# Fourier layers, inverse transform: two steps at a time, channel products of both and then the products along y of both

**Trace summary.** How to read it: one execution, slowest core, us unless ns; L and a number is a source line. 1 busy time by engine, 2 the same in 40 slices (tenths; PEclk the granted TensorE clock), 3 DMA queues, 4 the chain that set the end, 5 groups by cost and what they waited for, 6 DMA issues and landing times. The chain is left out here.

```text
span 2867.2 us, 64739 instructions
## 1 busy us (share of the span) xinstructions
PE 2090.3 (73%) x27717; PEld 1579.8 (55%) x27717; DVE 1610.3 (56%) x3353; ACT 1102.9 (38%) x1872; POOL 138.8 (5%) x83
## 2 busy tenths in 40 slices
PE   5499778978898789908866677675666666634997
PEld 3366656665666666206654555554555555524775
DVE  7356666666666656123355544546666666654344
ACT  6346664575557655612322232232111111111343
POOL 7000000000000000010010000001000000013000
PEclk8799899988898889957778898897777777765898
DMA  3200000000000000030000000000000000000001
GB/s 130 76 1 3 3 2 35 3 3 2 35 2 3 3 2 2 1 62 0 0 0 1 0 0 0 0 0 1 1 0 0 0 0 0 0 0 0 0 0 22
DMA packets 20576, 28.06 MB, mean 10 GB/s; under 512 B 16689, under 2 KB 18738, under 8 KB 19317
## 3 DMA queue, kind: packets, MB, share of 16 engines
q1 hardware_dynamic: 20408, 25.55, 3.2%
HBM read 23.45 MB, written 2.10 MB: 9 GB/s over the span
## 5 line engine op out<-in xcount | busy, mean ns | idle before, releaser
L569 ACT ACTIVATE fno_V<-ps,fno_wb_col 128x512 f32<-128x512 f32 x256 | 164.2, 687 | 211.9 <-DVE fno_XS L517 211.9
L517 DVE BATCH_NORM_STATS2 fno_XS<-ps 128x6 f32<-128x512 f32 x256 | 165.8, 690 | 132.6 <-PE ps L469 132.6
L317 DVE COPY fno_stage<-ps 128x512 f32<-128x512 f32 x200 | 137.8, 691 | 133.0 <-PE ps L224 128.2
L285 ACT ACTIVATE fno_XS<-ps 32x288 f32<-32x288 f32 x256 | 172.1, 672 | 45.8 <-PE ps L252 37.2
L282 DVE COPY fno_XS<-ps 32x288 f32<-32x288 f32 x256 | 172.4, 673 | 27.9 <-PE ps L252 17.9
L469 PEld LDWEIGHTS ps<-fno_iy,fno_XS 48*128 48x128 f32 x2048 | 124.2, 187 | 104.5 <-issue 104.5
L291 ACT ACTIVATE fno_V<-fno_V,fno_agg 128x512 f32<-128x512 f32 x192 | 148.2, 807 | 4.1 <-DVE fno_agg L553 2.6
L469 PE MATMUL ps<-fno_iy,fno_XS 48*128 48x128 f32 x2048 | 148.7, 285 | 0.0
L466 PE MATMUL ps<-fno_V,fno_conv 64*64 64x512 f32 x1024 | 140.4, 619 | 0.6
L224 PE MATMUL ps<-fno_ident,fno_V 128*128 128x128 f32 x768 | 134.8, 304 | 0.0
L235 PE MATMUL ps<-fno_fy,fno_stage 128*32 128x48 f32 x6400 | 117.2, 219 | 13.4 <-DVE fno_stage L317 7.2
(11 more groups left out here) (369 smaller groups left out, 4517.8 us busy)
## 6 DMA issues: line engine op xcount, KB each, us to landing
fno_W<-in_modes SPq DMA_DIRECT2D x4, 2304.0 KB, 8.8
fno_V<-in_zero SPq DMA_DIRECT2D x2, 2800.0 KB
out<-H SPq DMA_DIRECT2D x6, 256.0 KB, 4.5
H<-in_txt SPq DMA_DIRECT2D x4, 256.0 KB, 5.3
fno_V<-in_zero SPq DMA_DIRECT2D x2, 400.0 KB
fno_V<-in_grid SPq DMA_DIRECT2D x2, 336.0 KB
fno_XS<-in_x SPq DMA_DIRECT2D x1, 512.0 KB
fno_V<-in_lifts SPq DMA_DIRECT2D x1, 512.0 KB
```

Of the source, the lines that this page charges most:

```text
L285: return nc.scalar.activation(dst, src, ACT.Copy)
L317: nc.vector.tensor_copy(VB[t % 3].rearrange("p t n -> p (t n)"), ps[:, t % 3, :]).then_inc(s_vb, 1)
L517: nc.vector.bn_stats(stats[:, unit(p, s, e), :], ps[:, 4 + 2 * (s % 2) + e, :]).then_inc(s_st, 1)
L569: act.activation(V[:, 2 * p + e, 512 * s:512 * (s + 1)], ps[:, 4 + 2 * (s % 2) + e, :], ACT.Identity, bias=wb_col[:]).then_inc(s_vw, 1)
```

**Starting point.**

| | before |
|---|---|
| median of 3 runs | 2862.82 us (2858.74 to 2864.35) |
| the profiled execution's own time | 2869.09 us |
| its span | 2867.2 us |
| TensorE busy, share of the span | 2090.3 us, 73% |
| VectorE busy | 1610.3 us, 56% |
| ScalarE busy | 1102.9 us, 38% |
| 155 to 253 us (first inverse stage): TensorE / VectorE / ScalarE busy | 96.80 / 63.79 / 48.88 of 98.00 us |
| granted TensorE clock in that stretch | 1.00 |

**Reference program.**

```python
def _fourier_layer(v, W1, W2):
    x_ft = jnp.fft.rfft2(v)
    out1 = jnp.einsum('bixy,ioxy->boxy', x_ft[:, :, :M1, :M2], W1)
    out2 = jnp.einsum('bixy,ioxy->boxy', x_ft[:, :, -M1:, :M2], W2)
    ...                                   # the rest of out_ft is zero
    return jnp.fft.irfft2(out_ft, s=(Sx, Sy))

for i in range(4):
    x1 = _fourier_layer(v, W1, W2)
    x2 = jnp.einsum('bcxy,cd->bdxy', v, w_w[i]) + w_b[i][None, :, None, None]
    v = x1 + x2
    mean = jnp.mean(v, axis=(0, 2, 3), keepdims=True)
    var = jnp.var(v, axis=(0, 2, 3), keepdims=True)
    v = (v - mean) * jax.lax.rsqrt(var + BN_EPS)
    v = v * bn_g[i][None, :, None, None] + bn_b[i][None, :, None, None]
    if i < 3:
        v = jax.nn.relu(v)
```

**Modification.** The function that makes one step is split in two: `channels` (with the wait for the banks) and `along_y` (with the wait for `G2`). For each even step the loop now issues the channel products of steps s and s+1, then the products along y of s and s+1. What stood between the steps (turns and products along x) stays at its place in the loop, so that the work of s and that of s+1 both follow behind the two steps. VectorE's and ScalarE's programs are not changed.

```diff
-        def sums(p, s):
+        def channels(p, s):
             u = unit(p, s, 0)
-            pe.wait_ge(s_g2, m * 4 * NQ + 8 * p + s + 1)
             if u >= 4:
                 pe.wait_ge(s_vw, m * 64 + u - 2)
             bank = [ps[:, 4 + 2 * (s % 2) + e, :] for e in range(2)]
...
+
+        def along_y(p, s):
+            pe.wait_ge(s_g2, m * 4 * NQ + 8 * p + s + 1)
+            bank = [ps[:, 4 + 2 * (s % 2) + e, :] for e in range(2)]
             for j in range(4):
...
             for s in range(NSUB):
-                sums(p, s)
+                if s % 2 == 0:
+                    channels(p, s); channels(p, s + 1)
+                    along_y(p, s); along_y(p, s + 1)
                 if s < 2:
                     for n in (4 + 2 * s, 5 + 2 * s):
                         turn_g(p, n)
```

**Effect.** Slower: a run takes 3.2% more time than it did.

The changed kernel takes 2952.22 us in the median (2940.99 to 2968.26), the kernel before 2861.32 us in the runs beside it: ratio 1.0321, interval 1.0262 to 1.038. It is 91 us slower; the forecast was 2909 us. The profiled execution took 2961.46 us, its span is 2959.7 us, 92.5 us above that of before.

What follows compares the result with a forecast made beforehand. TensorE was taken as the limit of the four inverse stages; waits for all four banks and for copies add about 11.5 us per layer, 46 us over four layers, giving 2909 us, between 2888 and 2930.

Steps and rivals of the forecast that it cites:

- The direction: Whole kernel: slower 0.89, faster 0.07, within 0.2% 0.04.
- the main cause: Inverse stages: both steps' channel products precede the first products along y, which wait for all four banks; 2.75 us per image pair.
- The count of the single steps: Inverse stages: extra time counted per two steps, 1.2 us in the last image pair, 2.75 us per other image pair.
- Two steps of the last image pair: Last image pair of an inverse stage: next statistics start at 5.6 us instead of 4.37, plus 1.2 us per two steps.
- Two steps with products along x between: Other image pairs: second product along x waits for ScalarE's copy of the first; 7.7 us where it was 6.80.
- the next two: Other image pairs, the following two steps: by the same count they lose 0.9 us.
- the two after them: Other image pairs, the two steps after those: lose 0.85 us, statistics standing behind two copies.
- the sum: Inverse stages: 3 x 2.75, then 0.85 + 2 x 1.2 in the last pair, about 11.5 us per layer, 46 us for four.
- nothing else overlaps with the stage: Whole kernel: the inverse stages' loss of about 11.5 us per layer adds directly, 46 us over four layers.

**Why the prediction was wrong in size.**

The direction and the main cause were right: the main cause of the slowdown is that channel products of two steps ahead of the first products along y need all four PSUM banks, so TensorE stands still until VectorE and ScalarE have emptied them. The four inverse stages went from 388.8 to 445.1 us, 56.3 us of the 92.5 us that the profiled execution lost; with VectorE's statistics and ScalarE's write-back cut to 64 of a bank's 512 columns, the same pairs lost 9.8 us (called the short drain below). The forecast, 2909 us and at most 2930, had 46 us, all of it in these stages. Beyond it came 10.3 us in the stages, 16.7 in the recurrence and 25.8 in the attention, less 6.3 elsewhere; without what happened outside the stages the time would have lain in the range.

- The count of the single steps held, a little high. Two steps of the last image pair were put at 5.6 us where they had taken 4.37, and took 5.48. Two steps with products along x between were put at 7.7 us and took 7.66; the next two, put at 0.9 us more than before, took 201.35 to 208.22, 6.87 us against 6.01; the two after them, put at 0.85 us more, took 6.95 against 6.25. With each pair of steps at the shortest that it took, the four stages are 427.4 us against 388.2: 39 us lost where the sum had 46. The waits agree: TensorE waited 25.2 us for write-backs, and 41.9 instead of 12.6 us for the copies between the products along x. That is 54.5 us, less about 16 us that the paired order gave back with the short drain.
- The first step that failed: the sum, 46 us for four layers, took each piece at the full clock of before. The granted clock of these stages fell from 1.00 to 0.95 to 0.97, and sixteen channel products that take 1.95 us at the full 2.4 GHz took 3.52 us in this stretch, most of it at the other level, 1.2 GHz:

```profile
165.00:168.20 3.20, 1.81 (x22) 1.40 (x18) 1.32 (x3) 3.20 (x8) 0.00 (x0) 1.00 0.00 0
168.20:171.70 3.50, 3.50 (x19) 0.78 (x18) 0.80 (x2) 0.18 (x1) 0.00 (x0) 0.53 0.02 5
...
195.10:198.30 3.20, 1.81 (x25) 1.42 (x21) 1.32 (x3) 3.20 (x8) 0.00 (x0) 1.00 0.03 5
198.20:200.20 2.00, 2.00 (x20) 0.55 (x18) 0.88 (x2) 0.27 (x1) 0.00 (x0) 1.00 0.00 0
```

  The first row is what went ahead: TensorE was busy for 1.81 of 3.20 us, then the clock fell. The third row is just as idle, and no fall followed. Over the four stages ten of the 64 pairs of steps took about 1.6 us longer than the same pair elsewhere (9.22 to 9.36 us instead of 7.66, or 8.51 instead of 6.86), and the starts of two stages were slower too. Together that is 17 us more than before, which with the 39 us makes up the loss of 56. That the forecast for the stages came as near as 10 us is in part luck: it was 7 us high on the waits and had nothing for the clock. With the short drain the same order ran at a granted clock of 0.99 to 1.00, so the clock fell with the waits. The Trainium skill, in "TensorE: Matmul & The Clock Gate", part 1, has the clock withheld unless activity releases it, at two levels; the trace agrees, with the same products at 3.52 and 1.95 us.
- The second, and larger in time: "nothing else overlaps with the stage", so that only the changed stage was counted. The recurrence, which begins 830 us after the last inverse stage and is untouched, went from 619.9 to 636.6 us. Its loop on TensorE is 1657 instructions per turn in the trace, and the change had made the program ahead of it 120 instructions shorter. With the order of before but that shorter program it took 643.2 us, with the paired order and 120 already fulfilled waits put back 619.9 us. Instruction packets, the transfers of the queue that brings the engines their programs, number 6 in the trace of this stage with the program as long as before and 52 in the changed kernel. Turns whose first product on TensorE is held up by "issue", a wait for nothing that the profile shows, start about 3 us late; in the changed kernel these are five of eight, and seven where the order of before had the shorter program:

```profile
PE ps L1665 <- issue: 22.6, 5, 4.8
```

```profile
2114.98 0.69 DVE L1657 TENSOR_TENSOR rw_xn<-XC,rstd 128x192 f32 x2 [0.42 <-DVE H L1984]
2118.83 0.18 PEld L1665 LDWEIGHTS ps<-tok_ident 128*128 128x128 f32 x1 [4.94 <-issue]
2118.86 0.45 PE L1665 MATMUL ps<-tok_ident 128*128 128x128 f32 x1 [4.79 <-issue]
```

  and in the kernel before:

```profile
2037.57 0.69 DVE L1652 TENSOR_TENSOR rw_xn<-XC,rstd 128x192 f32 x2 [0.42 <-DVE H L1979]
...
2038.08 0.45 PE L1660 MATMUL ps<-tok_ident 128*128 128x128 f32 x1 [1.41 <-DVE rw_xn L1652]
```

  From the input's start to the product it is 3.88 us, where it was 0.51. The Trainium skill, in "Runtime: NRT & Kernel Launch", section "Instruction fetch mechanics", says that instructions come in blocks of 16 KiB and that a taken branch to code that isn't at hand waits for a fetch. The trace agrees with both: 3.00 MB in 183 packets is 16.4 KB each, and the late products are the first of a turn. An estimate from that page's 64 bytes per instruction puts the loop at 6.5 such blocks, so that 120 instructions, half a block, can change how many it touches. The runs show that the loss comes and goes with the 120 instructions; that it is through the loop's place in such blocks is argued.
- The attention's 25.8 us can't be put down to the change by these runs. Its length was 222.7 and 245.4 us in two kernels that differ only in how many columns the drain of the inverse stages handles, 217.1 and 222.5 us in two kernels with the short program, 248.5 us after the change and 260.6 us with the pairs and 120 fulfilled waits put back; the granted clock there was 0.60 to 0.78, lower where it was longer. The kernel before ran at 2857.9 to 2868.39 us in eight of 13 executions and at 2888.03 to 2905.4 in five, with a lower mean granted clock in each of the five (0.819 to 0.825 against 0.832 to 0.835). So a part of the measured 91 us may be where the clock happened to stand; the four executions after the change, 2940.99 to 2968.26 us, spread by about as much.

What stays open: which start of the attention brings which clock, and whether the paired order makes its long form likelier (the two kernels with pairs and the drain uncut had the two longest); why one and the same pause of TensorE is followed by a fall of the clock in some places only; and why the recurrence's loop reloads in some turns and not in others with one and the same program.

**What to carry to other kernels.**

Before grouping work by kind, count the buffers that each group needs at once: putting two steps' first halves together made TensorE need four banks instead of two, and what was a pipeline became fill and drain (5.48 us instead of 4.37 for two steps), for some 0.25 us saved per two steps. Look also at what then stands side by side: with nothing between them, the second of two groups of products into the same banks waits for the copy of the first (1.39 us). And count at the clock that the new waits leave: 17 of the stages' 56 us were lost there. When a change alters the number of instructions of an engine, compare the loops that lie behind it too: a large loop can begin to reload its code.

**What was not expected of the hardware.**

A stage that the change didn't touch lost 16.7 us because the program ahead of it was 120 instructions shorter, and putting as many already fulfilled waits back restored 619.9 us to the tenth. One and the same attention took 217.1 to 260.6 us in six kernels, with the granted clock between 0.78 and 0.60. And in the kernel before, where TensorE was busy for 99% of each inverse stage (96.11 of 97.30 us), a drain of 64 instead of 512 columns still saved 12 us in four stages, of which the profile had listed only 4 as waits of TensorE (12.6 us for the copies between the products along x, then 8.5).
